# Cross-attention on one core: four maxima of the step after next put ahead of the values of tiles 6 and 7

**Profiler page.** How to read it: one execution, slowest core, us unless ns; L and a number is a source line. 1 busy time by engine, 2 the same in 40 slices (tenths; PEclk the granted TensorE clock), 3 DMA queues, 4 the chain that set the end, 5 groups by cost and what they waited for, 6 DMA issues and landing times.

```text
span 696.8 us, 10761 instructions
## 1 busy us (share of the span) xinstructions
PE 664.4 (95%) x3537; PEld 390.2 (56%) x3537; DVE 454.1 (65%) x494; ACT 339.1 (49%) x614; POOL 392.6 (56%) x107
## 2 busy tenths in 40 slices
PE   2799999989999999999999999999999999899998
PEld 2577787844444454454544445444544454578886
DVE  6764343059878788787887878878878676733231
ACT  3741121255566666566666657566675666400000
POOL 1000000057588797887977979779797798900000
PEclk9999999999999999999999999999999999999999
DMA  9712000344615426154261442624515104033131
GB/s 343 203 36 72 31 31 1 74 121 119 151 48 137 101 69 160 42 133 106 62 166 47 121 116 60 158 57 111 131 37 136 62 11 143 31 120 121 60 120 60
DMA packets 40286, 68.10 MB, mean 98 GB/s; under 512 B 5668, under 2 KB 22694, under 8 KB 40238
## 3 DMA queue, kind: packets, MB, share of 16 engines
q1 hardware_dynamic: 39956, 67.25, 35.2%
q10 hardware_dynamic: 292, 0.40, 0.2%
HBM read 25.18 MB, written 4.19 MB: 42 GB/s over the span
## 4 chain that ended last, share of the span: by engine, by line
PE 88%; DVE 4%; ACT 3%; SPq 2%; DMA 1%; issue 1%; POOL 0%; ACTq 0%; DVEq 0%; POOLq 0%
PE MX L946 19%; PE SX L968 18%; PE PV L984 18%; PE MX L1102 13%; PE MX L974 6%; PE SX L909 5%; PE PV L909 5%; PE MX L886 2%; PE SX L901 1%; PE MX L956 1%; DMA PR<-in_x 1%; ACT PR L546 1%; PE MX L880 1%; ACT PR L636 1%; DVE R L717 1%
## 5 line engine op out<-in xcount | busy, mean ns | idle before, releaser
L758 DVE TENSOR_REDUCE mx<-MX 128x1 f32<-128x1024 f32 x256 | 302.6, 1215 | 75.9 <-PE MX L946 69.8
L636 ACT ACTIVATE PR<-SX 128x512 f32<-128x512 f32 x512 | 268.9, 601 | 146.2 <-PE SX L968 140.2
L507 POOL TENSOR_TENSOR acc<-acc,PR 128x2048 f32<-128x2048 f32 x64 | 294.1, 4596 | 8.7 <-POOL acc L507 7.6
L507 POOL TENSOR_TENSOR acc<-PR 128x2048 f32<-128x2048 f32 x16 | 73.4, 4590 | 208.9 <-ACT PR L636 208.9
L968 PE MATMUL SX<-R 99*128 99x512 f32 x512 | 173.5, 418 | 3.2 <-ACT PR L636 3.0
L946 PE MATMUL MX<-R 97*128 97x512 f32 x512 | 170.6, 416 | 4.7 <-DMA R<-R 1.6
L968 PEld LDWEIGHTS SX<-R 99*128 99x128 f32 x512 | 89.8, 188 | 89.3 <-ACT PR L636 64.3
L984 PE MATMUL PV<-PR,C 128*32 128x512 f32 x1024 | 136.4, 605 | 0.1
L946 PEld LDWEIGHTS MX<-R 97*128 97x128 f32 x512 | 88.7, 190 | 67.4 <-DVE mx L758 47.1
L855 DVE TENSOR_TENSOR PR<-PR,MX 128x512 f32<-128x512 f32 x16 | 10.9, 686 | 53.3 <-PE MX L1102 51.8
L984 PEld LDWEIGHTS PV<-PR,C 128*32 128x32 f32 x1024 | 20.1, 108 | 44.8 <-ACT PR L636 28.6
(11 more groups left out here) (84 smaller groups left out, 472.6 us busy)
## 6 DMA issues: line engine op xcount, KB each, us to landing
R<-KTh SPq DMA_DIRECT2D x60, 256.0 KB, 4.2
PR<-in_x SPq DMA_DIRECT2D x16, 512.0 KB, 4.1
C<-in_ctx SPq DMA_DIRECT2D x16, 512.0 KB, 3.4
R<-QT SPq DMA_DIRECT2D x62, 128.0 KB, 2.5
R<-KTl SPq DMA_DIRECT2D x60, 128.0 KB, 3.8
acc<-in_L_xattn_Wq SPq DMA_DIRECT2D x8, 512.0 KB, 3.7
C<-in_L_xattn_Wout SPq DMA_DIRECT2D x8, 512.0 KB, 3.4
R<-QT SPq DMA_DIRECT2D x62, 64.0 KB, 2.1
```

The source lines that it names most:

```text
L507: nc.gpsimd.tensor_tensor(acc[:, :, :], a, PR[:, tt % RING, :, :], ALU.add).then_inc(pool_used, 1)
L636: nc.scalar.activation(PR[:, tt % RING, h, :], SX[bank(HPG * tt + h)][:, :], ACT.Exp, scale=SCALE).then_inc(exp_done, 1)
L758: nc.vector.tensor_reduce(mx[:, u % 2, i:i + 1], MX[par][:, :], mybir.AxisListType.X, ALU.max, negate=True).then_inc(mx_freed, 1)
```

**Timings so far.**

| what | value |
|---|---|
| time, median of 3 runs | 700.71 us (698.27 to 701.65) |
| time of the profiled execution | 698.58 us |
| its span | 696.8 us |
| PE busy | 664.4 us, 95% |
| DVE busy | 454.1 us, 65% |
| ACT busy | 339.1 us, 49% |
| POOL busy | 392.6 us, 56% |
| granted TensorE clock | 1.0 |
| reduction of one max item (DVE, 256 of them) | 1215 ns mean |
| exponential of one score (ACT, 512 of them) | 601 ns mean |

**Computes.**

```python
# x (2, 512, 1024); ctx (2, 1024, 1024) is both keys and values; 32 heads of 32
h = (x - mean(x)) * rsqrt(var(x) + 1e-5) * gamma + beta
Q = split_heads(h @ Wq.T); K = V = split_heads(ctx)
scores = einsum('bhsd,bhtd->bhst', Q, K) * 32 ** -0.5      # masked with -inf
probs = softmax(scores)                                     # over t
attn = merge_heads(einsum('bhst,bhtd->bhsd', probs, V))
return x + attn @ Wout.T
```

**Modification.** In the table `STEP`, which holds for the steps 1 to 14, the order of the items in tiles 6 and 7 changes. In tile 6 maximum 0 of the step after next moves from behind the bias item to the place behind scores 0 and 1; the bias item stays behind the values, alone. In tile 7 maximum 2 moves from behind the values to the place behind scores 0 and 1. As the order of items sets the buffers, the bias item now takes the other MX buffer. Directly behind the step's last maximum the bias item waits for that maximum to be reduced; behind another item it waits, like all others, for the item two before it, which is that same maximum. Steps 0, 14 (tile 7) and 15 have no such maxima there or a table of their own.

```diff
     (maxima(1, 12), [], maxima(1, 13)),
     (maxima(1, 14), [], maxima(1, 15)),
-    ([], bias(1) + maxima(2, 0), maxima(2, 1)),
-    ([], maxima(2, 2), maxima(2, 3)),
+    (maxima(2, 0), bias(1), maxima(2, 1)),
+    (maxima(2, 2), [], maxima(2, 3)),
 ]
```

**Forecast.** It took the steps to be bound by TensorE, busy 95% of the span, so only short stalls could go: 0.16 plus 0.12 us, 0.28 us in 13 steps, 3.6 us, 700.7 to 697.1 us; range 694.8 to 699.6.

**After the run.** About level: a run takes 0.46% less time than it did.

The changed kernel takes 697.8 us (median of 22 runs, 694.57 to 701.7) where the kernel before takes 700.19 us (22 runs). The ratio of the two is 0.9954, with a 95% interval of 0.9938 to 0.9969: 0.46% faster, or 3.2 us (2.2 to 4.3). The two medians lie 2.4 us apart and the two lowest times 3.1 us (694.57 and 697.63); the text goes by the ratio. The profiled execution took 697.61 us with a span of 695.8 us.

A forecast was written before the change was run, and what follows sets the result against it.

The forecast's parts named there:

- Tile 0, predicted 0.16 us a step: Tile 0 of each step: with maximum 2 ahead of tile 7's values, maximum 4's stall goes, 0.16 us a step.
- Tile 6, predicted 0.12 us: Tile 6: the values' wait for the last exponential goes (0.1 us), maximum 1's wait probably stays in part; 0.12 us.
- Tile 7, predicted as free: Tile 7: maximum 2 moves ahead of its values; the prediction counted no cost for this tile.
- The two moves as one term: Tiles 6 and 7: the gains of 0.16 and 0.12 us added to 0.28 us in each of 13 steps.
- The case for slower: Bias rows, sent 0.4 us later, might arrive late: each step waits some 0.3 us net, about 704.5 us; chance 0.06.
- The likeliest outcome by the prediction: Whole kernel: faster by more than half a per cent, chance 0.53; within half a per cent 0.41, slower 0.06.

**Why the prediction was right, and which terms were off.**

**The cause.** The change is faster because TensorE, which is busy 95% of the span, waits less in each of 13 steps: 28.31 us a step instead of 28.60. About half of the gain lies in tile 0 of the next step. Two MX buffers alternate, and an item can only start when VectorE has reduced the item two before it, at 1.2 us a reduction. Before, the maxima 2, 3 and 4 came 1.02 us apart, so maximum 4 waited in every step; spread out, it does not. That this was VectorE's pace was shown by making each reduction read 512 of the 1024 keys: then the old order has no stall there either (1.04 us from tile 0's scores to its values, as the new order has), and the new order is ahead by 0.14 us a step instead of 0.29. The other half lies in tile 6. It stays with halved reductions, and it is there with the new tile 6 alone (3.18 us instead of 3.35), so the order of tile 6 makes it. Which of tile 6's two waits gave how much is read from the trace and was not tested by a run of its own.

**Tile 0, predicted 0.16 us a step: right.** From scores to values it fell from 1.20 to 1.03 us, which is the pace of a tile without a wait.

**Tile 6, predicted 0.12 us: it was 0.18.** The prediction let maximum 1 go on waiting in part, now for the reduction of maximum 0. It does not lose by it: by the trace the two reductions that free its buffer end at 311.82 us, and it starts at 311.99, 0.56 us behind its scores, which is the unhindered pace behind values or a transpose. So nearly all of the wait for the bias's subtraction went. The wait for the last exponential went only in part: 0.65 us from scores to values before, and 0.58 us from the maximum to the values now, against 0.55 in a tile that does not wait.

**Tile 7, predicted as free: it costs 0.04 us.** The sum over the three tiles is 0.31 us by their starts and 0.29 us by the step, against the 0.28 predicted. That the sum fits so closely is in part luck: tile 6 was counted 0.06 us too low and tile 7 0.04 us too low in cost, and the two nearly cancel.

**The two moves as one term: they are not two.** The prediction added up what each move brings, as if each brought it by itself. With maximum 2 ahead of tile 7's values and tile 6 left as it was, a step costs 0.31 us more, and the kernel is 0.5% slower (705.76 against 701.66 us), because maximum 2 then waits for a reduction that queues behind the bias's subtraction. With the new tile 6 and the old tile 7 a step gains 0.09 us, and no difference in time can be told (ratio 0.9992, 0.9967 to 1.0016). Together they bring 0.29. The first makes room on VectorE for the second, and the second gives tile 7's values a maximum to wait behind. The sum was right only because it was read for both together.

**The case for slower: it came true once, not 13 times.** The prediction feared that the bias rows would reach the next step's first score too late. They are sent 2.57 us ahead of it instead of 3.14, and land in 1.8 us, so in the usual step nothing waits. For step 14 alone they landed in 3.3 us, and the step lost 0.68 us to its first score and 0.78 us to the next bias item. The load of Wout beside them was not the cause: put off by 4.8 us, it left the wait as it was. A fetch of TensorE's instructions was: with TensorE's program shifted by 64 instructions the fetch moved ahead of the bias item, the rows landed in 1.8 us and the wait was gone. The old order sent its rows 0.57 us further ahead of the score that needs them, and its fetch came about 6 us behind the bias item.

**The sum.** 13 steps at 0.29 us are 3.8 us; less 0.78 us for step 14, 3.0 us. From the first bias item to that of step 14 the trace has 440.01 us before and 436.69 us after, 3.3 us less; the runs have a ratio of 0.9954 (0.9938 to 0.9969), or 3.2 us. The forecast was a gain of 3.6 us, from 700.7 to 697.1; measured were 700.19 and 697.8 us. The interval holds 3.6 us too, so the times alone do not show the forecast to be off; the traces show one term that it lacked, the step that lost 0.78 us. The likeliest outcome by the prediction, more than half a per cent faster (0.53), is not what the ratio says: 0.46% is within half a per cent (0.41), though by its interval the other is possible.

**What to carry to other kernels.**

With two buffers handed back by a slower engine, look for items of the fast engine that stand closer together than the slow engine's time per item, and spread them evenly; the profile names them as a short idle time before a weight load, repeated in every step. (In this kernel tile 4 still has such a wait, 1.21 us from scores to values where 1.04 is possible.) Judge such moves together: a move that frees a buffer sooner can be what makes the next move pay, and that one alone can lose more than both gain. When a move eats into the lead of a small transfer, look for the step in which that transfer is slowest, not at its usual time.

**What the runs showed of the hardware.**

A fetch of instructions can delay a small transfer: one packet of 0.02 MB on the instruction queue, beside two transfers of 8 KB, and the second landed in 3.3 us instead of 1.8. In all eight traces the transfer landed late (3.1 to 3.4 us) when the packet came 0.5 to 1.0 us behind its issue, and in 1.8 us when it did not. Where the fetch falls depends on how many instructions lie before it: 64 more waits on TensorE moved it from about 2.3 us behind the bias item to about 0.8 us ahead of it.
The Trainium skill, page "Runtime: NRT & Kernel Launch", section "Instruction fetch mechanics", says that a sequencer refills its instruction memory in blocks of 16 KiB by a DMA queue of its own, and calls the cost mostly hidden. The size agrees here (17 packets, 0.28 MB on that queue); TensorE's own work shows no gap while the packet is under way, but the transfer that ran beside it was 1.5 us late.

The granted clock fell, in the profiled execution of the changed kernel, to 0.57 and 0.58 in the two stretches from 592 to 596 us, for part of them at the lower level (1.2 GHz); TensorE had stood idle for 1.68 us just before. The same idle time stands at the same place in the kernel before, whose clock stayed at 1.00. It cost 1.5 us in that execution. The eight profiled executions all have this idle time (1.67 to 1.69 us). The clock fell behind it in the five with the new tile 7 and held in the three with the old one. That is too few to put it down to the change, whose moved items lie in the steps before: over the whole of an execution the mean granted clock was 0.983 to 1.0 in 22 of the changed kernel and 0.985 to 1.0 in 18 of the kernel before, so it falls somewhere with either. Why it held in three of the eight, no run here shows.
